# The node stage of a fused graph pass in eight steps in place of fifteen

## The edit

The constant of the node stage goes from 15 to 8, and the parts of the stage move to new steps. ScalarE does three of its parts (sigmoid, root, features) at the beginning of a step and VectorE its parts at the end of one, so that the two take turns with one part of each to a step. The formula of LAG has STAGES in place of the literal 14, which makes LAG 61 in place of 67. The operations themselves, their sizes and their waits are the same.

```diff
--- before.py
+++ after.py
@@ -26,7 +26,7 @@
 TABLES = 3
 MSGS = 6
 DRIFT = 64
-STAGES = 15
+STAGES = 8
 AHEAD = 4
 LATER = 2
 CB = 5
@@ -598,7 +598,7 @@
         begins.append(G * groups_before[b] + 4)
         if b > 0:
             begins[b] = max(begins[b], begins[b - 1] + STAGES)
-    lag = max(begins[blocks_before[g] - 1] + 14 + AHEAD - G * g for g in range(NG))
+    lag = max(begins[blocks_before[g] - 1] + STAGES + AHEAD - G * g for g in range(NG))
     return groups_before, blocks_before, begins, lag
 
 
@@ -732,7 +732,7 @@
                     if begin - 8 == step:
                         load_block(blk)
                 for blk, k in stage_at.get(step, ()):
-                    if k == 13:
+                    if k == 7:
                         store_maps(blk, min(max(t + 1, 0), R))
                         blocks_stored = blk + 1
                     if k == STAGES:
@@ -983,17 +983,17 @@
                     if at == 4:
                         late_index(g)
                 for blk, k in stage_at.get(step, ()):
+                    if k == 0:
+                        node_pre(blk)
                     if k == 1:
-                        node_pre(blk)
+                        node_gate(blk)
+                    if k == 2:
+                        node_scale(blk)
                     if k == 3:
-                        node_gate(blk)
-                    if k == 5:
-                        node_scale(blk)
+                        node_split(blk)
+                    if k == 6:
+                        node_lin_b(blk)
                     if k == 7:
-                        node_split(blk)
-                    if k == 12:
-                        node_lin_b(blk)
-                    if k == 14:
                         node_parts(blk)
 
         @block.scalar
@@ -1067,6 +1067,13 @@
 
             for step in range(FIRST, LAST):
                 u = step - LAG
+                for blk, k in stage_at.get(step, ()):
+                    if k == 1:
+                        node_sig(blk)
+                    if k == 2:
+                        node_root(blk)
+                    if k == 3:
+                        node_features(blk)
                 if step % G == 0 and 0 < step // G <= NG:
                     evacuate(step // G - 1)
                 if 0 <= u < R:
@@ -1078,15 +1085,9 @@
                 if step % BT == 0 and 0 <= step // BT < BODIES:
                     hidden(step // BT, 1)
                 for blk, k in stage_at.get(step, ()):
-                    if k == 2:
-                        node_sig(blk)
                     if k == 4:
-                        node_root(blk)
-                    if k == 6:
-                        node_features(blk)
-                    if k == 8:
                         node_turned(blk)
-                    if k == 10:
+                    if k == 5:
                         node_lin_a(blk)
 
         @block.tensor
@@ -1195,13 +1196,13 @@
                 for blk, k in stage_at.get(step, ()):
                     if k == 0:
                         node_back(blk)
+                    if k == 4:
+                        node_turn(blk)
+                    if k == 5:
+                        node_lin_a(blk)
+                    if k == 6:
+                        node_lin_b(blk)
                     if k == 7:
-                        node_turn(blk)
-                    if k == 9:
-                        node_lin_a(blk)
-                    if k == 11:
-                        node_lin_b(blk)
-                    if k == 13:
                         node_parts(blk)
                 if 0 <= u < R:
                     late_messages(u)
```

## What the kernel has to compute

```python
h = relu(layernorm(x))
x = x + layer0(h, node_vec1, src, dst, edge_attr_4, edge_attr_64)   # (6250, 160)
h = relu(layernorm(x))
x = x + layer1(h, (src, dst), edge_attr_4)

# layer0: gather the projected features of the source of each edge, weigh them
#         with a small MLP of edge_attr_64, segment_sum to dst, project, gate
# layer1: message of an edge = f(h[dst], edge_attr_4), segment_sum to src,
#         then a bilinear update of every node
```

## Baseline

| what | value |
|---|---|
| median of three runs | 3879.17 us (3873.65 to 3882.32) |
| profiled execution, its own time | 3879.22 us |
| its span in the trace | 3877.4 us |
| busy, TensorE / GpSimd / VectorE / ScalarE | 80% / 77% / 62% / 45% |
| gather with an index (L753), 831 times | 867.0 us busy |
| scatter with an index (L765), 831 times | 1365.3 us busy |

### One profiled run, no edit

How to read it: one execution, slowest core, us unless ns; L and a number is a source line. 1 busy time by engine, 2 the same in 40 slices (tenths; PEclk the granted TensorE clock), 3 DMA queues, 4 the chain that set the end, 5 groups by cost and what they waited for, 6 DMA issues and landing times. The chain is left out here.

```text
span 3877.4 us, 69972 instructions
## 1 busy us (share of the span) xinstructions
PE 3096.0 (80%) x16382; PEld 2018.3 (52%) x16382; DVE 2412.3 (62%) x5801; ACT 1759.5 (45%) x6486; POOL 2992.4 (77%) x2003
## 2 busy tenths in 40 slices
PE   7788787778877777877777777888775898988887
PEld 4466666666666666666655656666552222222222
DVE  4346555555555555555555555555543888888887
ACT  4223333333333323333333333333333888888886
POOL 1246888888888888888888888888875888888887
PEclk9989888888789878878888888877856999999998
DMA  8425655566556556565556565565575111111110
GB/s 228 131 66 118 116 110 111 108 113 115 111 111 114 111 111 114 105 115 113 106 112 111 113 115 113 109 113 108 110 117 84 26 36 26 42 36 42 26 31 15
DMA packets 418707, 369.60 MB, mean 95 GB/s; under 512 B 84920, under 2 KB 373345, under 8 KB 418064
## 3 DMA queue, kind: packets, MB, share of 16 engines
q0 software_dynamic: 159552, 136.26, 25.1%
q1 hardware_dynamic: 255216, 216.53, 21.8%
q10 hardware_dynamic: 3552, 12.34, 0.8%
HBM read 238.50 MB, written 126.42 MB: 94 GB/s over the span
## 5 line engine op out<-in xcount | busy, mean ns | idle before, releaser
L765 POOL DMA_INDIRECT sums<-msg_late,idx_now x831 | 1365.3, 1643 | 271.8 <-issue 219.9
L753 POOL DMA_INDIRECT gathered<-table,src_i x831 | 867.0, 1043 | 404.8 <-issue 289.1
L1125 PEld LDWEIGHTS acc<-hot,msg 128*96 128x96 f32 (+1 forms) x6680 | 832.1, 196 | 482.3 <-issue 469.3
L1125 PE MATMUL acc<-hot,msg 128*96 128x64 f32 (+1 forms) x6680 | 837.7, 277 | 209.3 <-issue 151.9
L1022 ACT ACTIVATE msg_late<-msg_ps 128x160 f32<-128x160 f32 x831 | 249.1, 300 | 1428.4 <-PE msg_ps L1151 1339.9
L819 DVE TENSOR_TENSOR msg<-w_ps,gathered 128x256 f32<-128x256 f32 x418 | 177.0, 424 | 1012.8 <-DMA gathered<-table,src_i 654.6
L1406 ACT ACTIVATE y_terms<-ym,sums_in 125x64 f32<-125x64 f32 x3200 | 680.3, 462 | 128.0 <-PE ym L1484 127.2
L1151 PE MATMUL msg_ps<-window,turned_sb 80*128 80x160 f32 x1662 | 484.6, 379 | 32.3 <-ACT turned_sb L1028 26.3
L1108 PE MATMUL w_ps<-fc,hid 128*128 128x448 f32 x836 | 488.5, 673 | 0.6 <-ACT hid L1006 0.6
L1144 PE MATMUL turned_ps<-same,hot_late 128*80 128x128 f32 x1662 | 373.8, 312 | 0.0
L1342 POOL TENSOR_TENSOR half<-terms 125x1024 f32<-125x1024 f32 x100 | 235.6, 2356 | 138.7 <-DVE terms L1547 131.5
(11 more groups left out here) (191 smaller groups left out, 4319.3 us busy)
## 6 DMA issues: line engine op xcount, KB each, us to landing
src_rows<-in_src SPq DMA_DIRECT2D x167, 320.0 KB
window<-maps SPq DMA_DIRECT2D x831, 50.0 KB
maps<-maps SPq DMA_DIRECT2D x50, 390.6 KB
es<-in_edge_t SPq DMA_DIRECT2D x84, 192.0 KB
gathered<-table,src_i POOLq DMA_INDIRECT x831, 2.8
sums<-msg_late,idx_now POOLq DMA_INDIRECT x831
sums<-zeros ACTq DMA_DIRECT2D x24, 500.0 KB, 4.4
es<-in_edge_t SPq DMA_DIRECT2D x84, 128.0 KB
```

Of the source, the lines that this page charges most:

```text
L753: pool.indirect_dma_start(gathered[:, n % BT, :], None, d["table0"][:, :], bass.IndirectOffsetOnAxis(ap=e["src_i"][:, n:n + 1], axis=0)) \
L765: pool.indirect_dma_start(d["sums1"][t % TABLES][:, :], bass.IndirectOffsetOnAxis(ap=e["idx_now"][:, g % 3, k:k + 1], axis=0), msg_late[:, ...
L1125: mm = pe.matmul(acc[0:m, c, :, ds(off, WIN)], msg[:, n % MSGS, col:col + m], hot[:, g % 2, k, 1:5, :], start=False, stop=(k == G - 1), sk ...
```

## On the chip

New time over old: 0.9933, so faster.

The changed kernel takes 3852.2 us in the median of five runs (3841.8 to 3855.47), against 3877.61 us for the kernel before (five runs, 3872.47 to 3882.32). The ratio is 0.9933, 95% interval 0.9916 to 0.9949: 25 us less, where 6 us less had been forecast. The profiled execution of the changed kernel took 3852.2 us, its span is 3850.4 us, 27.0 us under the span of 3877.4 us before.

The account below looks back on a forecast made before the run. The prediction took GpSimd's gathers and scatters to bound the middle at 3.28 us a step; six fewer steps of LAG at about 1.0 us each gave 3879 - 6 = 3873 us, 8 times in 10 between 3864 and 3882 us.

Parts of the forecast that it names:

- VectorE's new order lies off the path, so a step of the middle keeps its length: Middle of the pass: extra waits among VectorE, ScalarE and TensorE cost nothing inside the slack; a step takes 3.28 us.
- GpSimd sets the pace: Middle of the pass: gather and scatter, 2.69 us, plus some 0.3 us idle before each fill 3.28 us a step.
- Six steps of LAG are worth about 6 us: Pipeline ends: gathers and scatters that ran alone now share steps; 2.2 + 2.1 - 3.28 = 1.0 us per step of LAG.
- The packed stage stays inside the slack: Node stage in eight steps: the other engines have some 13 us of slack over a block's 16.6 steps.
- The strongest way to the other side: Hand-overs hold TensorE and ScalarE, delaying messages: 0.6 us lost in each of 50 blocks, about 3903 us; slower by over 0.2%: 0.13.

## Looking back

### Why the prediction was wrong

**The main cause.** Before the change, GpSimd's gathers and scatters were held up by VectorE for longer in all than after it. A gather or scatter that begins while VectorE is in a long instruction with two inputs in SBUF waits until that one ends: a gather that began 0.31 us into a VectorE multiplication of 0.81 us took 1.37 us, while one that began 0.43 us into a one-input reduction of the same length took 0.99 us. The busy time of all gathers and scatters fell from 1365.3 + 867.0 = 2232.3 us to 2211.6 us, by 20.7 of the 27.0 us that the span lost; the number of instructions and their medians (988 and 1590 ns) stayed. The other 6.3 us are about what the shorter pipeline was forecast to bring.

**The step that failed: VectorE's new order lies off the path, so a step of the middle keeps its length.** The forecast took the mean durations of gather and scatter, 1.04 and 1.64 us, as GpSimd's own work, 3.28 us for a step with both, and put at nothing what moving VectorE's work does to them. The means held 0.055 and 0.053 us of hold-ups above the medians, 90.0 us in all, and these depend on which of VectorE's instructions run as a gather or scatter begins: after the change they were 69.3 us. The six steps that the middle took in did cost 3.28 us each; but the 753 that were there before became shorter too, from 3.302 to 3.279 us, 17.6 us in all. So the middle grew by 2.1 us in place of the forecast 19.7 us, and that is most of the error of the forecast.

**GpSimd sets the pace: right.** In 400 us of the middle it was 81% busy before and after the change, its idle time before each instruction had a median of 0.305 us in both, and the step became shorter by what its instructions lost.

**Six steps of LAG are worth about 6 us: right in kind, and in size as far as it can be told.** The stretches with gathers alone and with scatters alone fell by 13.9 and 14.6 us, forecast 13.2 and 12.6 us. In eight profiled kernels, what the span holds besides gathers and scatters was 1640 to 1652 us in the four with LAG 67 and 1633 to 1639 us in the four with LAG 61; the spread within each group is as large as the 6 us.

**The packed stage stays inside the slack: right as far as waits go.** No slowing was seen. With the packed stage alone, LAG held at 67, the kernel took 3857.8 us against 3876.6 us.

**That the hold-ups are what is paid for is shown by a pair of runs.** With VectorE's multiplication with two SBUF inputs (0.82 us, 167 times) done three times in a row, the changed kernel took 3893.7 us, 41 us more, and in its profiled execution gathers and scatters together grew by 35.1 us and the span by 32.5 us. With a reduction with one SBUF input (0.81 us, 167 times) done three times, it took 3852.7 us, the same as without. Both add some 275 us to VectorE. The trace of the kernel before says the same of its other instructions: the 301 gathers and scatters that began while VectorE multiplied one input in SBUF by one in PSUM (0.42 to 0.45 us) took at most 0.02 us more than their medians.

**That the kernel before stood unluckily is shown by moves that leave the rest alone.** With 15 steps and LAG 67 as before, and only VectorE's index work for the second layer (L854 to L884) moved by a step, the kernel took 3860.8 us (a step earlier) and 3853.3 us (a step later). The packed node stage alone gave 3857.8 us. The changed kernel with the index work back in its old place took 3850.1 us. Each took 16 to 26 us off gathers and scatters; they don't add up. So the gain beyond 6 us is not owed to eight steps in particular, or to engines taking turns: the change was one of several ways to leave a bad alignment, and that it gained four times the forecast was luck.

**The strongest way to the other side** was that late messages would reach GpSimd too late. GpSimd's waits for late messages before a scatter were 21.7 us in all before and 17.4 us after; it did not happen.

**What stays open.** Which order of VectorE's instructions will meet GpSimd how often can't be read ahead from these runs; that five of five other arrangements were better than the old one says only that the old one was a poor one. The hold-ups are known from one profiled execution of each kernel, and how far they differ from one execution to the next is not.

### What to carry to other kernels

Where an engine is full, compare the mean of its instructions with their median before taking the mean as a constant: what lies between them here, 55 ns of a gather's 1043 and 53 of a scatter's 1643, was 90 us of the kernel in all, and 21 us of it could be moved. When GpSimd sets the pace, look at which VectorE instructions with two SBUF inputs are running as its gathers begin; moving such work by one step, a change of one constant, brought 16 us in one direction and 23 us in the other, against 25 us for the whole rebuilding of the node stage. A gain of half a per cent after a rescheduling is no evidence for the reason it was made; shift something unrelated by a step and see whether that gives the same.

### What the hardware showed that was not expected

In the changed kernel, who begins first decides, to within 0.1 us. The longest VectorE instructions of the pass with two inputs in SBUF are L854, the comparison that fills same, and L868, the multiplication that fills earlier. In the middle of the pass, all 119 gathers and scatters that began 0.04 to 0.60 us into one of them were held; 36 that began from 0.10 us before it to 0.03 us after it were not (none took over 0.06 us more than the median). One of these, GpSimd first, then VectorE:

```profile
1812.90 1.59 POOL L765 DMA_INDIRECT sums<-msg_late,idx_now  x1 [0.30 <-DVE idx_now L884]
```

```profile
1812.97 0.81 DVE L854 TENSOR_TENSOR same<-src_rows,src_i 128x640 f32<-128x640 int32 x1
```

The scatter began 0.07 us before the comparison and took its usual 1.59 us. Where the two began closer still, it was VectorE that took longer, up to 0.89 us in place of a mean of 0.82 us:

```profile
1872.34 1.59 POOL L765 DMA_INDIRECT sums<-msg_late,idx_now  x1 [0.30 <-issue]
```

```profile
1872.32 0.89 DVE L868 TENSOR_TENSOR earlier<-same,before 128x640 f32<-128x640 f32 x1
```

The Trainium skill ("SBUF — State Buffer", section "Who interferes with whom") says that the order of issue decides who blocks; up to these 0.03 us, the changed kernel agrees.

The kernel before does not. There 25 gathers and scatters began within the same 0.10 us before to 0.03 us after L854 or L868, 19 of them before it or with it, and all 25 were held, by 0.66 us or more. What differs is the VectorE instruction ahead of the long one: L838, which folds a group's sums, or L847, which adds to agg_t. In the eight profiled kernels all 70 that began so close with L838 or L847 ahead were held, and of 154 with another instruction ahead two were. A missing gap between the two instructions is not the reason, since most of the others ran as straight into the long one. Nor are two SBUF inputs of the one ahead: L838 has two, L847 reads one of its inputs from PSUM, and L807, which has two as well, stood ahead of unheld ones. The reason is open.
